# A two-layer cross-attention kernel on eight cores: new order of the first softmax, a three-pass output projection, shorter norms, gate rows moved, and the last output in two column halves

## The chip, the cores and the metric

The kernel runs on the eight cores of one Trainium2 chip. Each core takes 4 of the 32 sequences and does the same work on them, with no exchange between cores. The time is the device time of the slowest core in microseconds. The kernel before took 121.87 us, the median of three runs (121.76 to 122.12).

## The reference, cut to what matters

```python
# layer 0: one attention over 1500 memory rows of width 128, gate, rms norm
memory_proj = einsum('bme,de->bmd', memory, W_mem)                   # x: 32 x 56 x 256
attn = softmax(einsum('bnd,bmd->bnm', x, memory_proj) / sqrt(256))
context = einsum('bnm,bmd->bnd', attn, memory_proj)
gate = sigmoid(concat([x, context]) @ W_gate.T + b_gate)
x = rmsnorm(x + gate * context, norm_w)
# layer 1: 16 heads of 64 over the same rows; the mask leaves only keys of the last 375
q = layernorm(x) @ Wq / 8;  k, v = split(memory @ Wkv)
out = softmax(where(mask, q @ k.T, -big)) @ v
x = x + tanh(attn_gate) * (out @ Wo)
x = x + tanh(ff_gate) * (gelu(layernorm(x) @ W1) @ W2)               # exact gelu, W1: 256 x 1024
```

## The kernel before, in words

Each engine has its program written out by hand in one block, and semaphores tie them together; nothing is scheduled by a tool. The 4 sequences of a core are two halves `h` of two sequences `j`. A half is 128 rows (2 x 64, of which 56 are used).

**Layer 0.** Of half 0 the memory rows arrive in three chunks (`ctx_arrived`), are transposed on TensorE (`turn`, L912), copied out by VectorE and ScalarE (`turned_in`), multiplied with the query (`scores0`, L923), reduced and exponentiated (`maximum0`, `exp0_own`), transposed back (`probs0_T`) and multiplied with the memory rows (`contexts0`, L949). Then come `contexts0_T`, the gate and memory projections (`projections0`), `fuse` (L673), the statistics on VectorE and GpSimd (`moments`, `stats` L304), `hat` (L692), two transposes (`rows1`) and the query projection (`queries1`). `gate_rows` and `gate_bias` add the rows of x and the bias to the gate's sum in PSUM. `keep_busy` issues matmuls whose results nobody reads. Half 1 of layer 0 finishes inside the loop of layer 1.

**Layer 1.** The loop `fast` runs over 28 tiles `n` of 128 rows (head and position) against the last 375 keys. Per tile TensorE makes the scores in three passes, since every operand is split into a high and a low part of type float32r (`score_tile`, L1031, four tiles ahead), transposes the probabilities (`probs_T`) and after 2 or 3 tiles multiplies with the values (`attend`). VectorE masks (`masked`, L725), normalises (`normalise`, L736) and takes the low part (`probs_lo`, L742); ScalarE takes the exponential (L452) and the high part (L459). The lines `if n == ...` set after which tile each other piece is issued, on each engine apart.

**Output projection, second norm, feed-forward.** `attention_out` (L1084) is four float32 matmuls of 256 columns per call, `residual` and `moments` follow on VectorE, `stats2` (L319) on GpSimd, `hat2` (L754) on VectorE, `rows2` (L1093), `hidden` (L1097) and `feed_forward_out` (L1108) on TensorE. `last_stage` (L1208) orders what comes after the loop. `results` (L766) adds and SP stores each half with one DMA (L275).

## Time and profile before

| | us |
|---|---|
| median of the runs | 121.87 |
| time of the profiled execution | 121.73 |
| its span, slowest core (core 7) | 119.9 |
| its span, fastest core (core 5) | 118.2 |
| TensorE matmul busy | 111.6 (93%) |
| VectorE busy | 71.0 (59%) |
| ScalarE busy | 60.9 (51%) |
| GpSimd busy | 19.6 (16%) |

The profile follows one execution on the slowest core. Busy shares are means over stages with different limits. The granted TensorE clock is 1.00 throughout. A matmul of type float32 shows as two instructions, so x8 stands for four matmuls. The duration of one matmul includes its pipeline, so what it costs its queue is read from the distance of starts.

### The profile page before, as it was taken

Reading aid. Unit: us, or ns where it says so; the run is one execution under the profiler, and the core shown is the slowest. Engines: PE = TensorE matmul, PEld = TensorE weight load, DVE = VectorE, ACT = ScalarE, POOL = GpSimd, SP = SyncE. Lnnn points to the kernel's source line nnn. Section 1 sums busy time; section 2 is a strip of 40 time slices with the busy share of each in tenths; the row PEclk is TensorE's granted clock in tenths of the full one; section 3 lists DMA queues with packets and bytes.
Section 4 is the critical chain, followed back from the end, with each engine's and each line's share of the span. In section 5 each row is a group of like instructions: output and inputs, shape, how many; then the busy total and the mean of one; then the engine's idle time right before and its main releaser. Section 6 shows DMA issues by size and latency. Waiting matters only on the chain.

```text
span 119.9 us, 2322 instructions; the slowest of 8 cores (118.2 to 119.9 us)
## 1 busy us (share of the span) xinstructions
PE 111.6 (93%) x832; PEld 95.7 (80%) x832; DVE 71.0 (59%) x212; ACT 60.9 (51%) x153; POOL 19.6 (16%) x31
## 2 busy tenths in 40 slices
PE   6989799999999999799998999999999999997990
PEld 6854558448997778699988989999998897986980
DVE  0525367458087899987689899957869510033001
ACT  4001785124962956096696877669386521901210
POOL 3000052349970420500000000000002000020000
DMA  3799999999895000000460000000000000001001
GB/s 125 183 282 297 335 299 342 336 246 268 288 307 213 5 0 0 0 5 0 107 243 5 0 0 3 0 5 0 0 0 0 0 5 0 0 0 47 11 8 46
DMA packets 3346, 12.03 MB, mean 100 GB/s; under 512 B 381, under 2 KB 770, under 8 KB 2946
## 3 DMA queue, kind: packets, MB, share of 16 engines
q1 hardware_dynamic: 3320, 11.83, 32.0%
q8 instruction: 8, 0.13, 0.5%
q14 instruction: 8, 0.07, 0.2%
q10 hardware_dynamic: 10, 0.00, 0.0%
HBM read 11.57 MB, written 0.26 MB: 99 GB/s over the span
## 4 chain that ended last, share of the span: by engine, by line
PE 61%; DVE 19%; DMA 6%; issue 6%; ACT 3%; SPq 1%; POOL 1%; DVEq 1%; ACTq 0%; POOLq 0%
PE ps L1104 6%; PE ps L1013 6%; DMA pack<-in_gate_w 6%; PE ps L1112 6%; PE ps L1051 5%; PE ps L1088 4%; PE ps L1040 4%; PE ps L1064 3%; DVE ctxT L725 3%; PE ps L1080 3%; PE ps L1066 3%; PE ps L1065 3%; DVE q_lo L717 3%; PE ps L967 2%; PE ps L1042 2%
## 5 line engine op out<-in xcount | busy, mean ns | idle before, releaser
L452 ACT ACTIVATE ctxT<-ctxT,cmin 128x375 f32<-128x375 f32 x28 | 17.0, 607 | 5.2 <-DVE cmin L725 4.8
L742 DVE TENSOR_TENSOR pT_lo<-ps,pT_hi 125x384 fp32r<-125x384 f32 x28 | 15.5, 552 | 4.8 <-ACT pT_hi L459 4.6
L725 DVE CUSTOM_DVE_ANT_0 ctxT<-ps,mbias 128x375 f32<-128x375 f32 x28 | 15.1, 541 | 2.0 <-PE ps L1042 1.2
L459 ACT ACTIVATE pT_hi<-ps 125x384 fp32r<-125x384 f32 x28 | 13.6, 485 | 3.0 <-PE ps L1051 3.0
L1051 PE MATMUL ps<-ident,ctxT 128*125 128x128 f32 x84 | 13.8, 274 | 0.1
L1051 PEld LDWEIGHTS ps<-ident,ctxT 128*125 128x125 f32 x84 | 12.7, 186 | 0.8 <-DVE ctxT L736 0.7
L736 DVE TENSOR_SCALAR ctxT<-ctxT,rsum 128x375 f32<-128x375 f32 x28 | 12.6, 450 | 1.0
L1040 PE MATMUL ps<-cT_hi,q_hi 128*128 128x376 f32 x28 | 11.5, 412 | 0.8 <-DVE cmin L725 0.7
L1064 PE MATMUL ps<-pT_hi,cn_hi 125*128 125x256 f32 (+1 forms) x36 | 11.8, 328 | 0.0
L1065 PE MATMUL ps<-pT_lo,cn_hi 125*128 125x256 f32 (+1 forms) x36 | 10.8, 300 | 0.0
L1066 PE MATMUL ps<-pT_hi,cn_lo 125*128 125x256 f32 (+1 forms) x36 | 10.8, 300 | 0.0
L322 POOL TENSOR_SCALAR small<-mv 128x1 f32<-128x1 f32 x2 | 0.5, 228 | 55.4 <-DVE mv L690 55.4
L1042 PE MATMUL ps<-cT_hi,q_lo 128*128 128x376 f32 x28 | 9.3, 334 | 0.0
L1041 PE MATMUL ps<-cT_lo,q_hi 128*128 128x376 f32 x28 | 9.3, 333 | 0.0
L464 ACT ACTIVATE oT<-ps 128x256 f32<-128x256 f32 (+1 forms) x12 | 5.0, 419 | 8.3 <-PE ps L1066 8.2
L1104 PE MATMUL ps<-ffT,w_shared 128*128 128x112 f32 x64 | 7.8, 277 | 0.7 <-DVE ffT L705 0.7
L1104 PEld LDWEIGHTS ps<-ffT,w_shared 128*128 128x128 f32 x64 | 7.4, 192 | 1.1 <-issue 0.9
L1013 PE MATMUL ps<-lnT,w_shared 128*128 128x112 f32 x64 | 7.7, 276 | 0.2 <-ACT lnT L427 0.2
L1013 PEld LDWEIGHTS ps<-lnT,w_shared 128*128 128x128 f32 x64 | 7.4, 192 | 0.3 <-issue 0.3
L1088 PE MATMUL ps<-wo,vT 128*128 128x256 f32 x32 | 7.6, 380 | 0.0
L1112 PE MATMUL ps<-ctxT,vT 128*128 128x256 f32 x32 | 7.2, 380 | 0.0
L1064 PEld LDWEIGHTS ps<-pT_hi,cn_hi 125*128 125x128 f32 x36 | 6.8, 188 | 0.3 <-issue 0.2
(121 smaller groups left out, 207.8 us busy)
## 6 DMA issues: line engine op xcount, KB each, us to landing
ctx<-in_ctx SPq DMA_DIRECT2D x6, 512.0 KB, 14.4
ctxT<-in_ctxt SPq DMA_DIRECT2D x3, 500.0 KB, 12.9
w_shared<-in_wq SPq DMA_DIRECT2D x2, 512.0 KB, 15.1
wo<-in_wo SPq DMA_DIRECT2D x1, 1024.0 KB, 21.0
ctxT<-in_w SPq DMA_DIRECT2D x1, 1024.0 KB, 7.3
w_shared<-in_w SPq DMA_DIRECT2D x1, 1024.0 KB, 5.8
wkT<-in_wkt SPq DMA_DIRECT2D x1, 512.0 KB, 16.1
wv<-in_wv SPq DMA_DIRECT2D x1, 512.0 KB, 19.7
```

What stands on the lines that cost most here:

```text
L452: nc.scalar.activation(v, v, ACT.Exp, bias=cmin[:, n:n + 1], scale=-1.0, accum_out=sums[:, n:n + 1]).then_inc(a_exp, 1)
L459: nc.scalar.activation(pT_hi[0:KP, u % 2, :, cols], transposed(n), ACT.Copy).then_inc(a_pT, 1)
L725: v.tensor_tensor_reduce(out=sc[:, n % RING, :], in0=ps[:, SB[n % 2], ODD:ODD + CH], in1=mbias[:, b, :], scale=-1.0, scalar=-NEG, op0=ALU. ...
L742: v.tensor_tensor(pT_lo[0:KP, u % 2, :, cols], transposed(n), pT_hi[0:KP, u % 2, :, cols].bitcast(fp32), ALU.subtract).then_inc(v_pT, 1)
L1013: ins = mm(ps[:, QB[h][k], i * T:(i + 1) * T], wq[:, k, t, i * 128:(i + 1) * 128], lnT[:, t, :], start=(t == 0), stop=(t == DT - 1))
L1040: mm(bank, q_hi[:, b, cols], cT_hi[:, b, :], start=True, stop=False)
L1051: ins = tr(ps[0:KP, TBANK + n % TB, t * 128:(t + 1) * 128], sc[:, n % RING, t * KP:(t + 1) * KP], ident[:, :])
L1064: mm(ps[:, OB, 0:w], cn_hi[0:KP, b, t, :], hi, start=(t == 0), stop=False)
L1065: mm(ps[:, OB, 0:w], cn_hi[0:KP, b, t, :], lo, start=False, stop=False)
L1066: ins = mm(ps[:, OB, 0:w], cn_lo[0:KP, b, t, :], hi, start=False, stop=(t == KT - 1))
L1104: ins = mm(ps[:, W1B[h][k], i * T:(i + 1) * T], w1[:, t, f * 128:(f + 1) * 128], ffT[:, t, :], start=(t == 0), stop=(t == DT - 1))
L1112: ins = mm(ps[:, YB[h], 0:D], h1T[:, h, f].rearrange("p j s -> p (j s)"), w2[:, f, :], start=(f == 0), stop=(f == FT - 1))
```

## The change

1. **Order of the first softmax.** The first memory chunk is loaded with two DMAs, one per sequence, and each half of the first `turn` waits for its own. `turn(2)` writes banks 5 and 6 and is issued ahead of `probs0_T` of chunk 0. One warm-up matmul is added.
2. **Gate rows.** The two gate-row matmuls and the bias of half 1 leave the loop and stand around `rows1(0)`, where four of the five filler matmuls were. The bias is added in two float32r passes instead of one float32 matmul. Banks are renumbered for it.
3. **Norms.** The small additions before the powers move from GpSimd to VectorE. The two transposes of a norm signal one by one, so VectorE waits only for the first. In the loop, `rows1(1)`, its copies and `queries1(1, ...)` come one tile later, and the low parts of the queries are taken in two pieces after `masked`.
4. **Three passes.** `Wo` is split into high and low parts inside the loop, in four cuts of 512 columns: a ScalarE copy each and a GpSimd subtraction each. The values are split too: ScalarE writes the high part, VectorE the low part (`values_lo`). Each call of the output projection is then twelve float32r matmuls of 256 columns. GpSimd clears the pad columns of the shared buffer again.
5. **Last stage.** Two matmuls of `hidden(0, 1)` come first, the last of the eight of `feed_forward_out(0, ...)` comes after `rows2(1)`, and `results` of half 0 comes after the copy of those rows.
6. **Last output.** Half 1 of the output is made as two halves of 128 columns in two banks: 16 matmuls of 128 columns instead of 8 of 256, two additions and two stores.

```diff
@@ sync
-            load_ctx(0, 0)
+            for j in range(J):
+                load(ctx[:, 0, 0, j].rearrange("p t e -> p (t e)"), ctx_in[0, 0, :, j * 4 * E:(j + 1) * 4 * E],
+                     first_ctx[j])
...
+            sp.wait_ge(v_out, 1)
+            sp.dma_start(out[0], yd[:, 0, :]).then_inc(out_st, 16)
+            for c in range(2):
+                cols = slice(c * D // 2, (c + 1) * D // 2)
+                sp.wait_ge(v_out, 2 + c)
+                sp.dma_start(out[1][:, cols], yd[:, 1, cols]).then_inc(out_st, 16)
@@ gpsimd, stats(h)
-                pool.wait_ge(p_w, 4 * h + 1)
-                pool.wait_ge(v_bn, h + 1)
-                g.tensor_tensor(u, w, mv[:, h, 1:2], ALU.add).then_inc(p_w, 1)
-                pool.wait_ge(p_w, 4 * h + 2)
+                pool.wait_ge(v_u, h + 1)
                 g.tensor_tensor(r2, u, neg_half[:, :], ALU.pow).then_inc(p_r2, 1)
...
+            def out_weights_lo(k):
+                cut = slice(2 * k, 2 * k + 2)
+                pool.wait_ge(a_wo, k + 1)
+                g.tensor_tensor(wo_lo[:, cut, :], wo[:, cut, :], wo_hi[:, cut, :].bitcast(fp32),
+                                ALU.subtract).then_inc(p_wo, 1)
@@ scalar
+            def out_weights_hi(k):
...
+                nc.scalar.activation(wo_hi[:, 2 * k:2 * k + 2, :], wo[:, 2 * k:2 * k + 2, :], ACT.Copy).then_inc(a_wo, 1)
...
+                    elif n in (6, 10, 14, 16):
+                        out_weights_hi((6, 10, 14, 16).index(n))
@@ vector, moments
+                if layer:
+                    v.tensor_scalar(small[:, h, 5:6], mv[:, k, 1:2], EPS1, None, ALU.add).then_inc(v_u2, 1)
+                else:
+                    dve.wait_ge(p_w, h + 1)
+                    v.tensor_tensor(small[:, h, 1:2], small[:, h, 0:1], mv[:, k, 1:2], ALU.add).then_inc(v_u, 1)
...
+            def values_lo(h, k):
+                cut = slice(4 * k, 4 * k + 4)
+                dve.wait_ge(p_pad_lo, 1)
+                dve.wait_ge(a_v, 2 * h + k + 1)
+                v.tensor_tensor(vT_lo[:, h, cut, :, 0:S],
+                                ps[:, VB[h][k], 0:4 * T].rearrange("p (k j s) -> p k j s", k=4, j=J),
+                                vT_hi[:, h, cut, :, 0:S].bitcast(fp32), ALU.subtract).then_inc(v_v, 1)
...
                 residual(1)
                 hat2(1)
-                results(0)
                 rows2_in(1)
+                results0()
@@ tensor
+            def attention_out_split(h, k):
+                pe.wait_ge(p_wo, 4)
+                pe.wait_ge(v_v, 2 * h + (2 if h == 0 else k + 1))
+                for j in range(4 * k, 4 * k + 4):
+                    hi, lo = [x[:, h, j].rearrange("p j s -> p (j s)") for x in (vT_hi, vT_lo)]
+                    mm(ps[:, ATTB[h], 0:D], hi, wo_hi[:, j, :], start=(j == 0), stop=False)
+                    mm(ps[:, ATTB[h], 0:D], hi, wo_lo[:, j, :], start=False, stop=False)
+                    ins = mm(ps[:, ATTB[h], 0:D], lo, wo_hi[:, j, :], start=False, stop=(j == HP - 1))
...
+            def feed_forward_out1(c):
+                cols = slice(c * D // 2, (c + 1) * D // 2)
+                for f in range(FT):
+                    if f % 4 == 0:
+                        pe.wait_ge(a_gelu, 3 + f // 4)
+                    ins = mm(ps[:, YB[1] + c, 0:D // 2], h1T[:, 1, f].rearrange("p j s -> p (j s)"), w2[:, f, cols],
+                             start=(f == 0), stop=(f == FT - 1))
+                ins.then_inc(pe_y, 1)
...
@@ tensor, the order
-            def last_stage():
-                attention_out(1, 0)
+            def last_stage(project):
+                hidden(0, 1, (0,))
+                project(1, 0)
                 values(1, 1)
-                hidden(0, 1)
-                attention_out(1, 1)
-                feed_forward_out(0, 0)
-                feed_forward_out(0, 1)
+                hidden(0, 1, (1, 2, 3))
+                project(1, 1)
+                feed_forward_out(0, (0, 1, 2, 3))
+                feed_forward_out(0, (4, 5, 6))
                 rows2(1)
+                feed_forward_out(0, (7,))
                 hidden(1, 0)
                 hidden(1, 1)
-                feed_forward_out(1, 0)
-                feed_forward_out(1, 1)
+                feed_forward_out1(0)
+                feed_forward_out1(1)
...
             scores0(0, (0,))
             turn(1)
+            turn(2)
             probs0_T(0, (0,))
-            turn(2)
             scores0(0, (1, 2))
             contexts0(0, 0)
             probs0_T(0, (1, 2))
+            gate_rows(0, (0,))
             contexts0(0, 1)
             contexts0(0, 2)
-            gate_rows(0, (0,))
...
             scores0(1)
-            keep_busy(2, 3)
+            gate_rows(1, (0,))
+            gate_bias(1)
             rows1(0)
-            keep_busy(2, 2)
+            gate_rows(1, (1,))
+            keep_busy(2, 1)
             queries1(0, 0)
```

TensorE's queue in the first softmax. `ident,ctx` are the transposes of the memory chunks (`turn`), `ident,p` those of the probabilities (`probs0_T`), `ctxT,q0T` the scores, `ctx,p0T` the contexts. Before:

```order
L920 MATMUL ps<-ident,ctx 128x125 x8
L909 MATMUL ps<-pack 128x256 x2
L935 MATMUL ps<-ctxT,q0T 64x500 x2
L920 MATMUL ps<-ident,ctx 128x125 x8
L945 MATMUL ps<-ident,p 125x128 x4
L920 MATMUL ps<-ident,ctx 128x125 x8
L935 MATMUL ps<-ctxT,q0T 64x500 x4
L967 MATMUL ps<-ctx,p0T 64x128 x8
L945 MATMUL ps<-ident,p 125x128 x8
L967 MATMUL ps<-ctx,p0T 64x128 x16
L978 MATMUL ps<-pack 128x256
```

Now:

```order
L1002 MATMUL ps<-ident,ctx 128x125 x8
L986 MATMUL ps<-pack 128x256 x2
L1017 MATMUL ps<-ctxT,q0T 64x500 x2
L1002 MATMUL ps<-ident,ctx 128x125 x16
L1027 MATMUL ps<-ident,p 125x128 x4
L1017 MATMUL ps<-ctxT,q0T 64x500 x4
L1048 MATMUL ps<-ctx,p0T 64x128 x8
L1027 MATMUL ps<-ident,p 125x128 x8
L1059 MATMUL ps<-pack 128x256
L1048 MATMUL ps<-ctx,p0T 64x128 x16
```

The third chunk's transposes now stand directly behind the second's, and the first gate-row matmul ahead of the last sixteen context matmuls.

TensorE's queue at the end of the program, from the last four matmuls of `hidden(0, 1)` and the last projection on. `ffT,w_shared` is `hidden`, `wo,vT` the output projection, `ctxT,vT` the feed-forward output (its weights lie in the buffer ctxT), `ident,ya` the transposes of `rows2`. Before:

```order
L1104 MATMUL ps<-ffT,w_shared 128x112 x8
L1088 MATMUL ps<-wo,vT 128x256 x4
L1112 MATMUL ps<-ctxT,vT 128x256 x8
L1000 MATMUL ps<-ident,ya 128x128 x2
L1104 MATMUL ps<-ffT,w_shared 128x112 x16
L1112 MATMUL ps<-ctxT,vT 128x256 x8
```

Now, from the last of the four groups of three passes on:

```order
L1172 MATMUL ps<-halves_w,vT_hi 128x256
L1173 MATMUL ps<-halves_w,vT_hi 128x256
L1174 MATMUL ps<-halves_w 128x256
L1208 MATMUL ps<-ctxT,vT 128x256 x7
L1082 MATMUL ps<-ident,ya 128x128 x2
L1208 MATMUL ps<-ctxT,vT 128x256
L1199 MATMUL ps<-ffT,w_shared 128x112 x16
L1219 MATMUL ps<-ctxT,vT 128x128 x16
```

One feed-forward matmul now lies behind the transposes, and the last eight matmuls are sixteen of half the width.

GpSimd's queue inside the loop and behind it. Before:

```order
L309 TENSOR_SCALAR small<-ssq 128x1
L312 TENSOR_TENSOR small<-small,mv 128x1
L314 TENSOR_TENSOR small<-small,neg_half 128x1
L315 TENSOR_SCALAR small<-ssq 128x1
L317 TENSOR_TENSOR small<-small,neg_half 128x1
L322 TENSOR_SCALAR small<-mv 128x1
L324 TENSOR_TENSOR small<-small,neg_half 128x1
```

Now:

```order
L326 TENSOR_SCALAR small<-ssq 128x1
L327 TENSOR_SCALAR small<-ssq 128x1
L329 TENSOR_TENSOR small<-small,neg_half 128x1
L331 TENSOR_TENSOR small<-small,neg_half 128x1
L387 MEMSET vT_hi 128x32x8
L388 MEMSET halves_w 128x32x8
L365 TENSOR_TENSOR halves_w<-wo,halves_w 128x512 x4
L372 MEMSET vT 128x16x8
L336 TENSOR_TENSOR small<-small,neg_half 128x1
```

The small additions are gone, and four subtractions of 128x512 stand in the loop where the queue was empty.

## Rows read from the trace of the kernel before

**Rows 1.** The page: busy time of each engine on the slowest core.
```profile
PE 111.6 (93%) x832; PEld 95.7 (80%) x832; DVE 71.0 (59%) x212; ACT 60.9 (51%) x153; POOL 19.6 (16%) x31
```

**Rows 2.** Busy time by stage: stretch, its length, each engine's busy time, clock, DMA.
```profile
37.20:50.40 13.20, 12.06 (x93) 10.01 (x89) 11.76 (x38) 7.01 (x20) 3.57 (x6) 1.00 0.04 16
61.00:78.00 17.00, 16.39 (x128) 15.51 (x127) 15.93 (x51) 13.20 (x36) 0.00 (x0) 1.00 0.06 25
95.00:109.90 14.90, 14.20 (x109) 12.43 (x109) 2.85 (x7) 4.95 (x9) 0.78 (x2) 1.00 0.01 2
```

**Rows 3.** Timeline, first softmax: start, length, instruction, idle before and releaser.
```profile
9.35 0.73 PEld L909 LDWEIGHTS ps<-pack 128*128 128x128 f32 x4 [0.36 <-DMA pack<-in_gate_w]
13.66 1.02 PE L920 MATMUL ps<-ident,ctx 125*128 125x125 f32 x8
14.61 1.90 PE L935 MATMUL ps<-ctxT,q0T 128*64 128x500 f32 x8
17.27 0.68 ACT L392 ACTIVATE p<-ps,m 128x500 f32<-128x500 f32 x1
18.80 1.97 PE L967 MATMUL ps<-ctx,p0T 125*64 125x128 f32 x32
```

**Rows 4.** Timeline, the norm of half 0.
```profile
25.43 0.19 POOL L312 TENSOR_TENSOR small<-small,mv 128x1 f32<-128x1 f32 x1 [0.47 <-DVE mv L690]
25.70 0.55 POOL L314 TENSOR_TENSOR small<-small,neg_half 128x1 f32<-128x1 f32 x1
```

**Rows 5.** Timeline, TensorE at the norm of half 1.
```profile
50.42 0.20 PEld L1000 LDWEIGHTS ps<-ident,ya 128*128 128x128 f32 x2 [1.11 <-DVE ya L695]
```

**Rows 6.** Chain of waits in order of time: start, length, what.
```profile
51.03 0.17 PE ps L1041
...
51.38 0.33 PE ps L1051 x3
...
103.79 1.74 PE ps L1088 x8
...
109.91 3.80 PE ps L1104 x32
113.70 3.48 PE ps L1112 x16
```

**Rows 7.** Timeline, float32r matmuls of 256 columns, two neighbours.
```profile
54.31 0.28 PE L1065 MATMUL ps<-pT_lo,cn_hi 125*128 125x256 f32 x1
54.43 0.28 PE L1066 MATMUL ps<-pT_hi,cn_lo 125*128 125x256 f32 x1
```

**Rows 8.** VectorE's normalise in ns (min/median/max), then the timeline at two places.
```profile
L736 DVE TENSOR_SCALAR ctxT<-ctxT,rsum x28: 414/417/1343, 39.5 to 92.8; 128x375 f32<-128x375 f32 x28
...
40.66 1.94 POOL L301 TENSOR_TENSOR cn_lo<-ctx,cn_hi 125x768 fp32r<-125x768 f32 x1 [5.26 <-ACT cn_hi L383]
41.46 1.34 DVE L736 TENSOR_SCALAR ctxT<-ctxT,rsum 128x375 f32<-128x375 f32 x1
...
74.64 0.49 ACT L459 ACTIVATE pT_hi<-ps 125x384 fp32r<-125x384 f32 x1
...
76.78 0.42 DVE L736 TENSOR_SCALAR ctxT<-ctxT,rsum 128x375 f32<-128x375 f32 x1
```

**Rows 9.** Durations of neighbours: a low part of 448 columns, an addition of 128, the stores.
```profile
L717 DVE TENSOR_TENSOR q_lo<-ps,q_hi x8: 614/615/625, 34.0 to 69.6; 128x448 fp32r<-128x448 f32 x8
L655 DVE SCALAR_TENSOR_TENSOR c<-ps,wr,c x2: 350/350/351, 20.2 to 20.9; 128x128 f32<-128x128 f32 x2
DMA to landing us min/median/max: 1.8/2.1/2.4
```

**Rows 10.** Timeline, from the second norm of half 1 to the end.
```profile
107.90 0.41 DVE L757 TENSOR_SCALAR ya<-x,mv,small 128x256 f32<-128x256 f32 x1 [1.06 <-POOL small L324]
108.82 0.38 PE L1000 MATMUL ps<-ident,ya 128*128 128x128 f32 x2
117.21 0.48 DVE L768 SCALAR_TENSOR_TENSOR yd<-ps,gates,x 128x256 f32<-128x256 f32 x1 [7.41 <-PE ps L1112]
```

More of the change, by code:

```diff
@@ L91, in xattn_kernel @@
         wmz = sb("wmz", [128, 2, D])
+        halves_w = lent("halves_w", [128, 3 * HP * D], f32r)
+        wo_hi, wo_lo = [halves_w[:, k * HP * D:(k + 1) * HP * D].rearrange("p (j n) -> p j n", j=HP) for k in range(2)]
+        vT_lo = halves_w[:, 2 * HP * D:].rearrange("p (h k j s) -> p h k j s", h=HALVES, k=HP, j=J)
         ctx = sb("ctx", [128, HALVES, 3, J, 4, E])
@@ L272, in _ @@
             load(w1[:, :, :], w1_in_d, w1_in)
-            for h in range(HALVES):
-                sp.wait_ge(v_out, h + 1)
-                sp.dma_start(out[h], yd[:, h, :]).then_inc(out_st, 16)
-            sp.wait_ge(out_st, 16 * HALVES)
+            sp.wait_ge(v_out, 1)
[4 more added lines that the diff above has]
+                sp.dma_start(out[1][:, cols], yd[:, 1, cols]).then_inc(out_st, 16)
+            sp.wait_ge(out_st, 16 * 3)
         @block.gpsimd
@@ L360, in _ @@
                 stats(1)
+                pool.wait_ge(pe_c0, 4)
+                g.memset(vT_hi[:, :, :, :, S:SP].bitcast(fp32), 0.0)
+                g.memset(vT_lo[:, :, :, :, S:SP].bitcast(fp32), 0.0).then_inc(p_pad_lo, 1)
+                for k in range(4):
+                    out_weights_lo(k)
+                hidden_pad(0)
                 stats2(0)
+                hidden_pad(1)
                 stats2(1)
@@ L557, in _ @@
             nc.scalar.activation(first_exp[:, :], ones[:, 0:1], ACT.Exp)
+            nc.scalar.activation(ones_r[:, :], ones[:, :], ACT.Copy).then_inc(a_ones, 1)
+            act.wait_ge(bias_in, 16)
+            nc.scalar.activation(bgate_hi[:, :], bgate[:, :], ACT.Copy).then_inc(a_bhi, 1)
             act.wait_ge(v_flag, 1)
@@ L712, in rows_in, with queries_lo @@
                 scale_shift(lnT, HATB[h], lnq_g, lnq_b).then_inc(v_lnT, 1)
-            def queries_lo(h, k):
-                for r in range(2):
+            def queries_lo(h, k, rows=(0, 1)):
+                for r in rows:
                     dve.wait_ge(a_q, 4 * h + 2 * k + r + 1)
@@ L881, in _ @@
                 last_stage()
-            results(1)
+            results1(0)
+            results1(1)
         @block.tensor
@@ L1094, in rows2, with hidden, feed_forward_out @@
                 pe.wait_ge(v_hat2, h + 1)
-                rows_T(HATB2[h], h).then_inc(pe_hatT2, 1)
-            def hidden(h, k):
+                rows_T(HATB2[h], h, pe_hatT2)
+            def hidden(h, k, tiles=range(4)):
                 pe.wait_ge(w1_in, 16)
                 pe.wait_ge(v_ffT, h + 1)
-                pe.wait_ge(a_ffT, h + 1)
-                for i in range(4):
+                for i in tiles:
                     f = 4 * k + i
                     for t in range(DT):
+                        if i == 0 and t == 1:
+                            pe.wait_ge(a_ffT, h + 1)
                         ins = mm(ps[:, W1B[h][k], i * T:(i + 1) * T], w1[:, t, f * 128:(f + 1) * 128],
                                  ffT[:, t, :], start=(t == 0), stop=(t == DT - 1))
-                ins.then_inc(pe_h, 1)
-            def feed_forward_out(h, k):
+                if i == 3:
+                    ins.then_inc(pe_h, 1)
+            def feed_forward_out(h, fs):
                 pe.wait_ge(w2_in, 16)
-                pe.wait_ge(a_gelu, 2 * h + k + 1)
-                for f in range(4 * k, 4 * k + 4):
+                pe.wait_ge(a_gelu, 2 * h + fs[-1] // 4 + 1)
+                for f in fs:
                     ins = mm(ps[:, YB[h], 0:D], h1T[:, h, f].rearrange("p j s -> p (j s)"), w2[:, f, :],
                              start=(f == 0), stop=(f == FT - 1))
-                if k:
+                if fs[-1] == FT - 1:
                     ins.then_inc(pe_y, 1)
+            def feed_forward_out1(c):
+                cols = slice(c * D // 2, (c + 1) * D // 2)
+                for f in range(FT):
[4 more added lines that the diff above has]
+                ins.then_inc(pe_y, 1)
             def general_attention(h):
```

183 lines of the change are left out of this document (110 added, 73 removed).

## The prediction, made before the changed kernel ran

> **What bounds the kernel now.** I read the page first: TensorE is busy 93% of the span, VectorE 59% [rows 1]. That is a mean, so the table by stage came next [rows 2]. In the stretch 37.2 to 50.4 VectorE has 11.76 us of work in 13.2 and TensorE also waits. From 61 to 78 both are near full (16.39 and 15.93 of 17.0). From 95 to 109.9 TensorE is alone: 14.20 of 14.9, VectorE 2.85. So a matmul saved behind 95 counts in full, one saved in the loop counts only where VectorE has air, and new VectorE work costs most between 61 and 78. Ahead of 37 the timeline shows one dependent line of work [rows 3, 4]: load, transposes, scores, maximum, exponential, transposes, contexts, norm. It begins when a load lands: TensorE waited 0.36 us for the gate weights at 9.35. The cores' spans differ by 1.7 us (118.2 to 119.9, in the table), which is no property of the order of work.
>
> **The change, part by part.** The sum is made against the profiled execution, 121.73 us for a span of 119.9 on the slowest core. The median of the runs is 121.87, 0.14 above it, and I add that at the end.
>
> *First softmax.* In the row before, the transposes of chunk 2 start at 13.66 and the eight score instructions at 14.61 [rows 3]. With the transposes behind chunk 1's they run while ScalarE takes the exponential of chunk 0, where TensorE had nothing. The scores of chunks 1 and 2 then start about 0.9 us earlier. The last exponential (17.27) follows them, but now a gate-row matmul stands ahead of the contexts, where before it ran behind them in the shadow of VectorE's additions. A float32 matmul of 256 columns costs 1.74/4 = 0.43 us [rows 6]. The contexts, at 18.80 before [rows 3], then start by -0.9 + 0.43, which I take as -0.45 us. Bounds: the line starts at the gate weights, and the extra DMA is issued ahead of theirs, so their landing can slip and the gain can be 0; if the smaller first load also brings the start forward it is -0.9. The added warm-up matmul lies where TensorE waits for loads; I put it at nothing.
>
> *Norms.* Before, GpSimd's addition and the step to its power take 0.27 (25.43 to 25.70) [rows 4]. I estimate 0.19 for it on VectorE, right behind the aggregate, with one crossing between the engines as before: -0.08. VectorE's first copy no longer waits for the second transpose, and the query matmuls no longer wait for ScalarE's copy at their start: -0.15. Together -0.23 at half 0. The gate rows of half 1 take the place of fillers there, and cost nothing.
>
> *Loop, first part.* The gate rows and bias (three float32 matmuls of 0.43) leave a stretch that VectorE bounds [rows 2], so by themselves they give nothing there. What gives something is that `rows1(1)` comes a tile later: TensorE stood idle 1.11 us for the normalised rows [rows 5], and can now do the next tile's scores and transposes (3 x 0.17 + 0.33 = 0.84 [rows 6]) in that time. VectorE gains a small addition of about 0.17, and the wait for the queries' copies can take some back: -0.45. Bounds: 0, if VectorE is the limit after it too; -0.95.
>
> *Three passes.* Four float32 matmuls cost 1.74 us [rows 6]; float32r matmuls of 256 columns start 0.12 apart [rows 7], so twelve cost 1.43: -0.30 per call, four calls. VectorE gets four low parts of 0.615 us for it (448 columns, as in [rows 9]). The two calls in the loop are followed by a chain through VectorE (projection, norm, rows), so for both together I count only -0.1. The two calls in the last stage count in full, -0.6, less 0.1 because the second waits for ScalarE's copy and then the low part, about 1.5 us, against six `hidden` matmuls (1.43 us by the row of 3.80 for sixteen [rows 6]) that cover it: -0.5.
>
> *The split of Wo.* Four ScalarE copies (0.68 us each, as the activation of 500 columns [rows 3], hidden where ScalarE waits: it has 13.20 us of work in 17.0 [rows 2]) and four GpSimd subtractions. By 1.94 us for 768 columns [rows 8] one of 512 takes 1.29. GpSimd is free, but the trace shows a price on VectorE: of 28 normalise instructions 27 take about 0.42 us, and the one that was issued while GpSimd subtracted took 1.34 and ended 0.2 us after it [rows 8]. At tile 16 ScalarE's high part ends at 75.13; the copy would end at 75.8, the subtraction run from 75.9 to 77.2, and the normalise due at 76.78 [rows 8] wait 0.4 us. Tiles 10 and 14 look alike, tile 6 lies where VectorE waits anyway: 1.2 us in all, of which I count half, +0.6, since part falls into VectorE's waits. Bounds: 0, and 4 x 0.92 (the one stretch measured) = +3.7.
> The Trainium skill, "SBUF — State Buffer", section "Who interferes with whom", says that GpSimd and a VectorE instruction in a mode that uses both port pairs lock each other out for a whole instruction, and that the one issued second blocks. The long row agrees in direction. By that rule all four meetings could cost up to the whole subtraction; that is the second rival.
>
> *Last stage.* From the end of the projection (103.79 + 1.74 = 105.53 [rows 6]) to the end of `hat2` (108.31 [rows 10]) it is 2.8 us now; seven feed-forward matmuls of 0.43 cover 3.0, so the transposes needn't wait. The eighth now lies behind the transposes. Before, `hidden(1, 0)` began 1.09 us after they did (108.82 [rows 10] to 109.91 [rows 6]), also because VectorE first did the output addition of half 0. That wait becomes about 0.80 and holds the eighth matmul: -0.43 - 0.27 = -0.7.
>
> *Last output.* Eight matmuls of 256 columns cost 3.48; sixteen of 112 columns cost 3.80, 0.2375 each [rows 6]. Of 128 columns I take 0.24: 3.84, +0.36. Bounds: 0.217 (half of 0.434, +0) and 0.27 (0.2375 scaled by 128/112, +0.86). The last addition shrinks from 0.48 to 0.35 [rows 9, 10]: -0.13. The last store holds half as many bytes; the two stores before took 1.8 and 2.4 us to land [rows 9], their difference not being one of size, so I take no gain (-0.3 to +0.2). Sum +0.24.
>
> Sum: -0.45 - 0.23 - 0.45 - 0.1 - 0.5 + 0.6 - 0.7 + 0.24 = -1.59. That is 121.73 - 1.59 = 120.14, and with the 0.14 to the median 120.3 us.
>
> **The rivals.**
> *The loop takes the gains back.* VectorE is near its limit from 37 to 50 and 61 to 78 [rows 2], and an earlier TensorE only waits longer; the gate weights land later by what the new order saves. Then the softmax and first-loop terms vanish: -1.59 + 0.9 = -0.69, 121.2 us. For it: VectorE's 15.93 of 17.0. Against it: TensorE's share there is higher still.
> *GpSimd blocks VectorE (slower).* Place: tiles 6 to 18, where each subtraction meets a normalise. At 0.92 us each and no cover it is +3.7 in place of +0.6: 121.87 - 1.59 + 3.1 = 123.4 us. The other terms give 2.19, so it turns the sign where a subtraction costs over 0.55 us. For it: the row of 1.34, and 15.93 us of VectorE work in 17.0 [rows 2]. Against it: ScalarE's place in its tile puts the end of the subtraction near the start of the normalise.
> *More comes through.* The subtractions fall into VectorE's waits (-0.6) and halves of 128 columns cost TensorE nothing more, with the smaller last addition (-0.36): -2.55, 119.3 us. For it: the first term's reasoning is per instruction and leaves out what small waits vanish on the way. Against it: 0.2375 for 112 columns.
>
> **How the numbers follow.** Forecast 0.58, loop takes it back 0.15, GpSimd blocks 0.14, more comes through 0.13. The forecast's own range is 119.6 to 121.0. The range 119.0 to 121.9 holds the forecast and the first and third rival and leaves out most of the second. About 0.3%, 0.37 us, is what a measurement here can tell from no change. Faster: 0.58 + 0.13 + 0.12 of the 0.15 = 0.83; the same: 0.03 from that rival and 0.02 from the second = 0.05; slower: 0.12.
>
> **What would show it.** The contexts of chunk 1 start about 0.45 us earlier behind the gate weights' landing. TensorE has no wait above 0.3 us ahead of the `rows1(1)` transposes. Four GpSimd subtractions of about 1.2 us, and up to three normalise instructions of 0.6 to 0.9; if three or more exceed 1.0, the second rival holds. From the end of the loop to the start of `hidden(1, 0)` about 1.2 us less. The last sixteen matmuls last 3.84 us. I am wrong if the loop's part (37 to 95) doesn't shrink, or if the last sixteen cost above 4.34.

## The result, and the profile after

The changed kernel takes 122.44 us (median of 22 runs, 121.81 to 123.83), the kernel before 122.15 in the same comparison. The ratio is 1.0046, with a 95% interval of 1.0023 to 1.0068: slightly slower. I had said 120.3 and 119.0 to 121.9, so the forecast was wrong in size and in sign.

First the clock of each core, which [rows 1] and [rows 2] did not make me ask about. The view lists span and mean granted TensorE clock of each core of the changed kernel:

```profile
core 3: 120.7 us, clock 0.986
...
core 5: 118.5 us, clock 1.000
core 6: 118.3 us, clock 1.000
core 7: 120.1 us, clock 0.986
```

In the kernel before all eight cores of the profiled run had 1.000. Over 19 runs of the changed one (152 core spans), 66 cores are at 1.000, with a mean span of 118.7 us, and 86 at 0.984 to 0.986, with 120.1. The slowest core, which is the time, is one of the latter in 19 of 19. The page of the slowest core shows where (PE's busy share and the clock in 40 slices of 3 us):

```profile
PE   6999899999999959999966999999999899999992
...
PEclk9999999999999999999998699999999999999999
```

Two slices of TensorE at 6, where it has little to do, and right behind them clock digits of 8 and 6. The table by stage shows the same, with the columns of [rows 2] (core 3):

```profile
37.20:50.40 13.20, 11.59 (x93) 10.08 (x89) 12.34 (x40) 8.50 (x24) 3.92 (x7) 1.00 0.06 24
61.00:78.00 17.00, 14.89 (x112) 14.16 (x110) 13.98 (x44) 12.19 (x34) 2.73 (x3) 0.90 0.07 27
95.00:109.90 14.90, 14.82 (x125) 13.47 (x126) 5.21 (x13) 5.46 (x11) 0.76 (x2) 1.00 0.01 2
```

From 61 to 78 TensorE was busy 16.39 of 17.0 us before and is 14.89 now, at a mean clock of 0.90. From 95 on it has lost nothing. In steps of 2 us, core 3:

```profile
60.00:62.00 2.00, 2.00 (x18) 1.87 (x16) 1.40 (x4) 1.76 (x6) 0.00 (x0) 1.00 0.98 410
62.00:64.00 2.00, 0.17 (x2) 0.00 (x0) 1.96 (x7) 2.00 (x6) 0.15 (x1) 1.00 0.03 12
64.00:66.00 2.00, 1.71 (x9) 1.71 (x10) 1.97 (x5) 0.43 (x2) 1.13 (x1) 0.83 0.00 0
66.00:68.00 2.00, 2.00 (x8) 2.00 (x7) 0.76 (x4) 0.00 (x0) 0.00 (x0) 0.50 0.03 8
68.00:70.00 2.00, 2.00 (x19) 1.88 (x20) 0.75 (x2) 1.66 (x5) 0.00 (x0) 0.82 0.00 0
```

TensorE works 0.17 us between 62 and 64, and VectorE is full. Then the granted clock goes from the level of 2.4 GHz to that of 1.2 (the 0.50) and is back at about 69: eight matmuls between 66 and 68, where later slices have 15 to 26. What TensorE waited for stands in the timeline of that core:

```profile
61.15 0.55 DVE L779 CUSTOM_DVE_ANT_0 ctxT<-ps,mbias 128x375 f32<-128x375 f32 x1 [0.48 <-PE ps L1124]
...
61.63 0.62 DVE L771 TENSOR_TENSOR q_lo<-ps,q_hi 128x448 fp32r<-128x448 f32 x1
...
63.15 0.54 DVE L779 CUSTOM_DVE_ANT_0 ctxT<-ps,mbias 128x375 f32<-128x375 f32 x1
...
63.61 0.62 DVE L771 TENSOR_TENSOR q_lo<-ps,q_hi 128x448 fp32r<-128x448 f32 x1
...
64.29 0.19 PEld L1122 LDWEIGHTS ps<-cT_hi,q_hi 128*128 128x128 f32 x1 [2.30 <-DVE q_lo L771]
...
66.12 0.52 PE L1146 MATMUL ps<-pT_hi,cn_hi 125*128 125x384 f32 x1
```

The two low parts of the absorbed queries of half 1 (`queries_lo(1, 0)`, L771) stand behind `masked(12)` and `masked(13)` (L779) since the change; before, both stood ahead of `masked(12)`. The scores of tile 14 need both. So TensorE waits 2.30 us at L1122, where it waited 0.66 before, as the timeline of the kernel before shows (core 7):

```profile
61.65 1.16 DVE L717 TENSOR_TENSOR q_lo<-ps,q_hi 128x448 fp32r<-128x448 f32 x2 [0.23 <-ACT q_hi L447]
...
63.38 0.19 PEld L1040 LDWEIGHTS ps<-cT_hi,q_hi 128*128 128x128 f32 x1 [0.66 <-DVE q_lo L717]
```

The last row of the changed kernel's timeline shows the price of the clock: the same matmul of 384 columns is 0.52 long here and 0.33 at full clock.

For the point by point I cut the program at TensorE's landmarks (first instruction of each call, from its timeline; mean over the eight cores, us):

| stretch | before | changed | my terms |
|---|---|---|---|
| start to gate weights | 8.75 | 8.98 | 0 |
| gate weights to `rows1(0)` | 17.46 | 17.20 | -0.45 and -0.08 |
| `rows1(0)` to `rows1(1)` | 23.60 | 23.24 | -0.15 |
| `rows1(1)` to `absorb(1, 0)` | 9.48 | 9.07 | -0.45 |
| `absorb(1, 0)` to `absorb(1, 1)` | 7.05 | 8.58 at full clock, 10.15 on core 3 | none |
| `absorb(1, 1)` to `rows2(0)` | 25.84 | 26.00 at full clock | -0.1 and +0.6 |
| `rows2(0)` to `rows2(1)` | 16.06 | 15.06 | -0.5 and -0.43 |
| `rows2(1)` to `hidden(1, 0)` | 1.09 | 0.85 | -0.27 |
| `hidden(1, 0)` to last output | 3.63 | 3.63 | 0 |
| last output's matmuls | 3.63 | 3.75 | +0.36 |
| from their end to the span's end | 2.74 | 2.37 | -0.13 |

From `rows1(0)` to the end of the last output's matmuls each stretch is the same to 0.05 us on all cores at full clock. All but one together give about -2.1 us. The remaining one, without a term in my sum, costs 1.53 and, on the cores whose clock falls, 1.57 more. Of the 1.57 up to 0.3 comes back in the next stretch (25.69 in place of 26.00 on core 3), so the mean spans differ by 1.4.

On the chips of the experiments whole dies were often held at a lower clock, whatever the kernel; the medians below are of runs without that, and beside them stands the mean span of all cores at a granted clock of 0.999 or more ("full clock"), which for the kernel before is 119.2 to 119.3 us on all three chips.

Single falls of the clock are not the changed kernel's alone. On the chips of the experiments, of the core spans with a mean clock above 0.9, the kernel before has 31 of 224 below 0.99, and the kernel of run 1 with its edits (runs 1 and 4 to 11) 12 of 474. One of these was looked into (run 5); why the kernel before has more of them stays open.

### The profile page after: what moved, and what is told of

Read it like the earlier page. It is cut to its first block, busy times and chain, and to the rows that moved or that the text cites. A ratio compares the mean times of both kernels' runs of the same rounds, so it can differ in the third digit from the quotient of the medians.

```text
span 120.7 us, 2407 instructions; the slowest of 8 cores (118.3 to 120.7 us)
## 1 busy us (share of the span) xinstructions
PE 111.6 (92%) x858; PEld 97.4 (81%) x858; DVE 74.4 (62%) x221; ACT 63.0 (52%) x159; POOL 25.4 (21%) x36
## 4 chain that ended last, share of the span: by engine, by line
PE 80%; DVE 13%; issue 3%; ACT 1%; DVEq 0%; ACTq 0%
PE ps L1199 6%; PE ps L1095 6%; PE ps L1133 5%; PE ps L1122 5%; PE ps L1017 5%; PE ps L1048 4%; PE ps L1146 4%; PE ps L1148 4%; PE ps L1147 4%; PE ps L1108 4%; PE ps L969 3%; PE ps L1123 3%; PE ps L1162 3%; PE ps L1124 3%; PE ps L1219 3%
## 5 line engine op out<-in xcount | busy, mean ns | idle before, releaser
L779 DVE CUSTOM_DVE_ANT_0 ctxT<-ps,mbias 128x375 f32<-128x375 f32 x28 | 15.1, 542 | 2.4 <-PE ps L1124 2.0
L790 DVE TENSOR_SCALAR ctxT<-ctxT,rsum 128x375 f32<-128x375 f32 x28 | 13.2, 472 | 1.0
L1122 PE MATMUL ps<-cT_hi,q_hi 128*128 128x376 f32 x28 | 11.3, 404 | 2.2 <-DVE q_lo L771 2.1
L1146 PE MATMUL ps<-pT_hi,cn_hi 125*128 125x256 f32 (+1 forms) x36 | 12.3, 341 | 0.0
L1147 PE MATMUL ps<-pT_lo,cn_hi 125*128 125x256 f32 (+1 forms) x36 | 11.4, 316 | 0.0
L1148 PE MATMUL ps<-pT_hi,cn_lo 125*128 125x256 f32 (+1 forms) x36 | 11.4, 315 | 0.0
L365 POOL TENSOR_TENSOR halves_w<-wo,halves_w 128x512 fp32r<-128x512 f32 x4 | 5.1, 1284 | 24.1 <-ACT halves_w L512 24.1
L1122 PEld LDWEIGHTS ps<-cT_hi,q_hi 128*128 128x128 f32 x28 | 5.4, 193 | 3.8 <-DVE q_lo L771 2.3
L1148 PEld LDWEIGHTS ps<-pT_hi,cn_lo 125*128 125x128 f32 x36 | 7.2, 201 | 0.0
```

The lines of the kernel that those rows point to most:

```text
L779: v.tensor_tensor_reduce(out=sc[:, n % RING, :], in0=ps[:, SB[n % 2], ODD:ODD + CH], in1=mbias[:, b, :], scale=-1.0, scalar=-NEG, op0=ALU. ...
L790: v.tensor_scalar(p, p, rsum[:, n:n + 1], None, ALU.mult).then_inc(v_prob, 1)
L1122: mm(bank, q_hi[:, b, cols], cT_hi[:, b, :], start=True, stop=False)
L1146: mm(ps[:, OB, 0:w], cn_hi[0:KP, b, t, :], hi, start=(t == 0), stop=False)
L1147: mm(ps[:, OB, 0:w], cn_hi[0:KP, b, t, :], lo, start=False, stop=False)
L1148: ins = mm(ps[:, OB, 0:w], cn_lo[0:KP, b, t, :], hi, start=False, stop=(t == KT - 1))
```

## Experiments

**Theory A:** the place of the low parts makes TensorE wait, and the near-empty stretch is what the lower clock follows. **Rival B:** the clock falls for another reason (gate rows that left the loop), and the wait is paid back later. The second set prices the terms of my sum, each as an edit of the first run's kernel.

### 1. The low parts ahead of the mask again

```diff
+                    elif n == 8:
+                        queries_lo(1, 0)
                     elif n == 12:
                         queries_lo(1, 1)
...
                     if n + LEAD < TILES:
                         masked(n + LEAD)
-                    if n in (8, 9):
-                        queries_lo(1, 0, (n - 8,))
```

> The changed kernel with one thing put back: both low parts of the absorbed queries of heads 0 to 3 of half 1 (queries_lo(1, 0)) stand ahead of masked(12) again, as in the kernel before. Theory A (the placing of these low parts made TensorE wait 2.3 us for tile 14's queries, and that near-empty stretch is followed by 3.4 us at half the granted clock): the stretch from absorb(1, 0) to absorb(1, 1) is 7.0 us as before, not 8.6 or 10.1; all eight cores show a granted clock of 1.000; the time is 120.0 to 120.7, ratio to the kernel before 0.982 to 0.990. Rival B (the clock falls for another reason, such as the gate rows that left the loop, and the wait costs TensorE nothing in the end): cores at 0.986 stay as frequent (about half), time 121.5 to 122.3.

Measured: `absorb(1, 0)` to `absorb(1, 1)` 7.05 us on all cores; all cores at 1.000; 119.61 to 120.23 us, median 119.98. The ratio of 0.966 (0.959 to 0.973) flatters it, since the kernel before took 123.6 and more on that chip, with a fall of the clock on at least one core in each of these runs. Cores at full clock: 117.2 us (44 spans). The 2 us steps on core 3, to be held against those above:

```profile
60.00:62.00 2.00, 1.50 (x12) 1.34 (x11) 1.74 (x6) 1.72 (x6) 0.00 (x0) 1.00 0.37 156
62.00:64.00 2.00, 2.00 (x12) 1.98 (x13) 1.97 (x7) 2.00 (x6) 0.45 (x1) 1.00 0.00 0
64.00:66.00 2.00, 2.00 (x19) 1.88 (x19) 1.51 (x6) 1.23 (x4) 0.97 (x1) 1.00 0.03 8
66.00:68.00 2.00, 2.00 (x22) 1.89 (x21) 1.96 (x7) 1.99 (x6) 0.00 (x0) 1.00 0.00 0
```

and its timeline (core 2), both low parts in one row and the wait behind them:

```profile
60.88 1.16 DVE L771 TENSOR_TENSOR q_lo<-ps,q_hi 128x448 fp32r<-128x448 f32 x2 [0.23 <-ACT q_hi L479]
...
61.96 0.54 DVE L779 CUSTOM_DVE_ANT_0 ctxT<-ps,mbias 128x375 f32<-128x375 f32 x1
...
62.62 0.19 PEld L1122 LDWEIGHTS ps<-cT_hi,q_hi 128*128 128x128 f32 x1 [0.66 <-DVE q_lo L771]
```

A holds, B falls. Repeated on another chip beside edits 6 to 8:

> The same kernel as the run with the low parts ahead, on another chip beside the next three, which are edits of it. Theory A: all cores at a granted clock of 1.000, absorb(1, 0) to absorb(1, 1) 7.0 us, 119.6 to 120.4 us, ratio to the kernel before 0.979 to 0.987.

Measured: 119.58 to 119.80 and one of 121.30, median 119.80, against 121.62 to 121.95 for the kernel before there, in runs without a fall of the clock; ratio 0.987 (0.978 to 0.995). 7.05 us again, full clock on all cores of the profiled run, 117.3 us (42 spans). This version beats both kernels, by about 1.9 us on before.

### 2. Filler matmuls in the wait

```diff
                 for n in range(-LEAD, TILES):
+                    if n == 10:
+                        pe.wait_ge(v_s, 13)
+                        keep_busy(SB[0], 8)
                     if n + LEAD < TILES:
                         score_tile(n + LEAD)
```

> The changed kernel with eight plain 128-column matmuls of TensorE into the free score bank ahead of score_tile(14), where it waits for the low parts; the order of VectorE is not touched. Theory A: the wait of 2.3 us is filled with work that gives nothing, so the stretch from absorb(1, 0) to absorb(1, 1) stays about 8.6 us on every core, but the granted clock is 1.000 on all eight; the slowest core loses its 1.4 us: 121.0 to 121.5. Rival B (the clock doesn't depend on this wait): cores at 0.986 as often as without, 122.2 to 122.6.

Measured: 8.59 us for the stretch, on every core; no core at 0.986 in any run; 120.81 to 122.23, median 121.46, cores at full clock 118.8 us (51 spans). TensorE's timeline there (core 6):

```profile
62.75 1.95 PE L974 MATMUL ps<-yd 128*128 128x128 f32 x16
65.03 0.44 PE L1122 MATMUL ps<-cT_hi,q_hi 128*128 128x376 f32 x1 [0.33 <-DVE q_lo L771]
```

1.95 us of work whose result nobody reads, the scores no earlier, and no fall of the clock in the 40 core spans of these five runs, where 86 of 152 had it. This separates the two costs: the wait by itself is 118.8 - 117.2 = 1.6 us of span, and the clock is the rest of the way to 120.1. Of the rivals only A allows this.

### 3. The same placing in the kernel before

```diff
-                    elif n == 8:
-                        queries_lo(1, 0)
...
                     if n + LEAD < TILES:
                         masked(n + LEAD)
+                    if n in (8, 9):
+                        queries_lo(1, 0, (n - 8,))
```

> The kernel before with only this piece of the change: queries_lo(1, 0) row by row behind masked(12) and masked(13). Theory A, if the placing is enough by itself: absorb(1, 0) to absorb(1, 1) 8.6 us or, where the clock falls, about 10; some cores at 0.986; time 123.3 to 125, ratio 1.012 to 1.025. Rival B (it hurts only together with the gate rows that left the loop and the later rows1(1)): within 0.5 us of the kernel before, all cores at 1.000.

Measured: the median would rest on a single run (127.54 us, with one core at 0.973, where I expected 123.3 to 125), so I give no ratio. By cores: 16 at full clock with 120.9 us, 18 at 0.986 with 122.4, against 119.2. The stretch is 8.6 us on cores 3 and 7 and 10.13 to 10.16 on cores 0, 1, 2 and 6. Two steps of 2 us on core 1, then on core 3:

```profile
64.00:66.00 2.00, 0.93 (x7) 0.93 (x7) 1.96 (x7) 0.73 (x3) 0.00 (x0) 1.00 0.00 0
66.00:68.00 2.00, 2.00 (x9) 2.00 (x8) 1.05 (x5) 0.00 (x0) 0.00 (x0) 0.51 0.03 8
```

```profile
64.00:66.00 2.00, 0.10 (x1) 0.10 (x1) 1.96 (x7) 1.51 (x5) 0.00 (x0) 1.00 0.00 0
66.00:68.00 2.00, 2.00 (x13) 2.00 (x14) 1.88 (x6) 0.05 (x1) 0.00 (x0) 1.00 0.03 8
```

So the placing is enough, with nothing else of the change. The subtractions on GpSimd have no part in the 8.6 us, since this kernel has none. And the same wait of 2.3 us is followed by the lower clock on one core and not on the other; what decides between them no run here shows.

### 4. Both low parts behind masked(12) only

```diff
+                    if n == 8:
+                        queries_lo(1, 0)
```
(behind `masked(n + LEAD)`, in place of the two lines for n in (8, 9))

> As the run with the low parts ahead, with both low parts right behind masked(12), neither behind masked(13). It splits the move into its halves. If what costs is that a low part stands behind masked(13) and so behind TensorE's tile 13 and VectorE's work of the next tile, absorb(1, 0) to absorb(1, 1) stays within 0.6 us of 7.04 (masked(12), 0.63 us, stands ahead of the low parts, and its result is wanted sooner) and the clock stays 1.000: 119.8 to 120.4. If any low part behind a mask step is enough, the stretch is 8 us or more, and the clock falls on some cores.

Measured: 7.30 us, +0.25; clock 1.000 or 0.999 on all cores of the profiled run, median 120.35, cores at full clock 117.6. Standing behind one mask step costs 0.25; the remaining 1.28 of the 1.53 come with the second low part standing behind `masked(13)`, and so behind VectorE's work for the tile ahead of it (reciprocal, normalise, low part). In the changed kernel `masked(13)`, at 63.15, waits for nothing but its own queue.

### 5. The last output in one piece

```diff
-                feed_forward_out1(0)
-                feed_forward_out1(1)
+                feed_forward_out(1, (0, 1, 2, 3))
+                feed_forward_out(1, (4, 5, 6, 7))
```
(and one addition and one store of 256 columns)

> As the run with the low parts ahead, and the last output in one piece again: eight matmuls of 256 columns, one addition, one store. By the traces of before and after, the last sixteen matmuls cost 0.11 us more than eight (3.75 against 3.64) and from the last matmul's start to the end of the span it is 0.3 us less (2.4 against 2.7). If the halves give 0.2 us, this is 0.2 slower than the run with the low parts ahead; if my prediction of +0.24 for them was right, it is 0.24 faster.

Measured: matmuls 3.63 (3.75 with halves), from their end to the span's end 2.73 (2.37 with halves). The halves give 0.24 us; cores at full clock 117.6 against 117.2. My term was +0.24. The end of the changed kernel (core 3), to be held against the last row of [rows 10]:

```profile
118.33 0.35 DVE L837 SCALAR_TENSOR_TENSOR yd<-ps,gates,x 128x128 f32<-128x128 f32 x1 [1.44 <-PE ps L1219]
118.71 0.33 SPq L292 DMA_DIRECT2D out_rows<-yd  x1
```

And the last store of the kernel before (core 7):

```profile
117.72 0.34 SPq L275 DMA_DIRECT2D out_rows<-yd  x1
```

From the store's issue to the end of the span it is 120.7 - 118.71 = 2.0 us, where it was 119.9 - 117.72 = 2.2 before. So the smaller store gives about 0.2 as well, and the addition its 0.13.
One core of this run (core 5, 119.5 us) shows a mean clock of 0.986 for another reason. It waited 1.8 us for the first contexts, and the steps of 2 us read:

```profile
8.00:10.00 2.00, 0.88 (x5) 0.65 (x6) 0.39 (x1) 0.39 (x1) 0.00 (x0) 1.00 0.98 328
10.00:12.00 2.00, 2.00 (x8) 0.74 (x7) 0.72 (x2) 0.20 (x1) 0.00 (x0) 0.71 0.99 334
12.00:14.00 2.00, 2.00 (x8) 1.31 (x7) 0.68 (x1) 0.48 (x1) 0.00 (x0) 0.50 1.02 309
```

The same pattern, behind a wait for a load.

### 6. The first softmax in its old order

```diff
             turn(1)
-            turn(2)
             probs0_T(0, (0,))
+            turn(2)
...
-            gate_rows(0, (0,))
             contexts0(0, 1)
             contexts0(0, 2)
+            gate_rows(0, (0,))
```
(and ScalarE's part of `turned_in(2)` behind its `probs0_in(0, 0)` again)

> As the run with the low parts ahead, with the first softmax of half 0 in its old order on TensorE and ScalarE (transposes of chunk 2 behind those of the probabilities of chunk 0, the gate rows behind the contexts); the split first load stays. From the gate weights to rows1(0) the traces show 17.4 to 17.6 us before and 16.9 to 17.7, mean 17.2, after. My prediction's term: this is 0.45 us slower. By the traces: 0.3 us slower. If the order gives nothing because chunk 2's load ends the wait: no difference.

Measured: gate weights to `rows1(0)` 17.40 us (17.33 to 17.42 over the cores), against 17.13 to 17.39, in the mean 17.24, in the ten profiled runs with the new order and the split first load (single cores 16.8 to 18.5). The new order gives about 0.15 us, not 0.45. It brings scatter over the cores that the old one doesn't have, and what makes it stands ahead of the third chunk's transposes (changed kernel, core 0, where the stretch is 16.91, then core 3, where it is 17.70):

```profile
12.46 1.70 PEld L1002 LDWEIGHTS ps<-ident,ctx 125*128 125x128 f32 x16 [0.79 <-issue]
```

```profile
12.86 0.84 PEld L1002 LDWEIGHTS ps<-ident,ctx 125*128 125x128 f32 x8 [0.55 <-issue]
```

On core 0 the sixteen transposes of the second and third chunk run as one, and on core 3 TensorE waits 0.55 us between them. Over the 80 cores of the ten runs 19 have no such wait and take 16.8 to 16.9 us, which is 0.5 less than with the old order, as I had forecast. The wait is 0.35 us in the mean of all 80. On the 40 cores where it is over 0.3 us, it ends in every one 0.06 us behind the last landing of the third chunk's load, by the semaphore events of the traces. So the landing of the third chunk takes the gain back.

### 7. The last stage in its old order

```diff
-                hidden(0, 1, (0,))
                 project(1, 0)
                 values(1, 1)
-                hidden(0, 1, (1, 2, 3))
+                hidden(0, 1)
                 project(1, 1)
                 feed_forward_out(0, (0, 1, 2, 3))
-                feed_forward_out(0, (4, 5, 6))
+                feed_forward_out(0, (4, 5, 6, 7))
                 rows2(1)
-                feed_forward_out(0, (7,))
```

> As the run with the low parts ahead, with the last stage in its old order (the first hidden tile not ahead of the projection, the eighth feed-forward matmul ahead of the transposes). My prediction's term: 0.7 us slower. By the traces rows2(0) to rows2(1) is 1.0 us less after and the wait behind rows2(1) 0.24 less, 1.24 in all, of which the projections in three passes are 0.6 at most: 0.6 to 0.8 slower.

Measured: `rows2(0)` to `rows2(1)` 15.76 against 15.06, +0.70 on every core; the wait behind `rows2(1)` stays at 0.85. Cores at full clock 117.9 against 117.3. My term was -0.7. (This edit and the next together would be 1.16; before to changed is 1.00, so they overlap by 0.16.) Two things make the 0.70. One is the eighth feed-forward matmul. The other is that in this run TensorE waits for the low part of the values ahead of the last stage's first projection, where the changed kernel has the first matmuls of `hidden` (the weight loads stand idle 0.37 us there). And 0.24 more came from `rows2(1)` to `hidden(1, 0)`, which this edit doesn't take back, since it leaves VectorE's order alone. VectorE in the kernel before (core 7), then in this run (core 3):

```profile
109.02 0.48 DVE L768 SCALAR_TENSOR_TENSOR yd<-ps,gates,x 128x256 f32<-128x256 f32 x1 [0.71 <-PE ps L1112]
109.42 0.39 DVE L705 TENSOR_SCALAR ffT<-ps,pack 128x112 f32<-128x112 f32 x1
```

```profile
107.31 0.39 DVE L759 TENSOR_SCALAR ffT<-ps,pack 128x112 f32<-128x112 f32 x1 [0.95 <-PE ps L1082]
107.62 0.48 DVE L830 SCALAR_TENSOR_TENSOR yd<-ps,gates,x 128x256 f32<-128x256 f32 x1
```

The copy of the rows (`ffT`) no longer stands behind the output addition of half 0: it starts 0.31 us after the transposes (107.00) in place of 0.60 (108.82).

### 8. The output projection in float32

```diff
-                        attention_out_split(0, 0)
+                        attention_out(0, 0)
...
-                for k in range(4):
-                    out_weights_lo(k)
```
(and so in the other calls, with the high and low parts of Wo and of the values left out)

> As the run with the low parts ahead, with the output projection in float32 again: no high and low parts of Wo and of the values, no subtractions on GpSimd, four low parts less on VectorE. My prediction's terms are -0.1 - 0.5 for the three passes and +0.6 for the subtractions: no difference. If the subtractions cost next to nothing, as the stretch from absorb(1, 1) to rows2(0) suggests (25.8 before, 25.7 to 26.0 after), this is 0.5 us slower. If they block VectorE at every meeting (my second rival), this is faster.

Measured: `rows2(0)` to `rows2(1)` 15.52, +0.46, which is the three passes' gain in the last stage (my term 0.5); `absorb(1, 1)` to `rows2(0)` 26.05 against 25.99, so in the loop split and subtractions together give 0.06 where my terms said +0.5. Cores at full clock 117.8 against 117.3.

### 9. Each of GpSimd's subtractions twice

```diff
+                g.tensor_tensor(wo_lo[:, cut, :], wo[:, cut, :], wo_hi[:, cut, :].bitcast(fp32),
+                                ALU.subtract).then_inc(p_twice, 1)
+                pool.wait_ge(p_twice, k + 1)
                 g.tensor_tensor(wo_lo[:, cut, :], wo[:, cut, :], wo_hi[:, cut, :].bitcast(fp32),
```

> As the run with the low parts ahead, with each of GpSimd's four subtractions of Wo done twice in a row. It doubles the suspected cost. My prediction's +0.6 for four would make this 0.6 us slower; my second rival (0.9 each) 3.7 slower. By the trace of the run with the low parts ahead a normalise ends 0.2 us behind a subtraction that it meets, and only where it was issued early in it does that cost anything; subtractions that last 2.6 us then meet one normalise in full each time: absorb(1, 1) to rows2(0), 26.0 now, grows by 0 to 1.5 us. If it doesn't grow, VectorE's waits swallow them.

Measured: `absorb(1, 1)` to `rows2(0)` 25.99, as before the doubling; cores at full clock 117.2. The timeline (core 6, GpSimd first, then VectorE's normalise):

```profile
54.44 1.29 POOL L365 TENSOR_TENSOR halves_w<-wo,halves_w 128x512 fp32r<-128x512 f32 x1 [4.62 <-ACT halves_w L515]
55.80 1.27 POOL L368 TENSOR_TENSOR halves_w<-wo,halves_w 128x512 fp32r<-128x512 f32 x1
...
71.84 1.30 POOL L365 TENSOR_TENSOR halves_w<-wo,halves_w 128x512 fp32r<-128x512 f32 x1 [4.79 <-ACT halves_w L515]
...
55.96 1.32 DVE L793 TENSOR_SCALAR ctxT<-ctxT,rsum 128x375 f32<-128x375 f32 x1
...
72.94 0.42 DVE L793 TENSOR_SCALAR ctxT<-ctxT,rsum 128x375 f32<-128x375 f32 x1
```

Of eight subtractions one blocks a normalise: it is issued 0.16 us into the subtraction and ends 0.21 behind it. The one at 72.94 is issued 0.20 before a subtraction ends and takes its usual 0.42. The Trainium skill, "SBUF — State Buffer", section "Who interferes with whom", has the first one to issue hold the shared ports for its whole instruction. The first row agrees. The second was issued with 0.20 us of the subtraction left and paid nothing, so the block ends about 0.2 us ahead of the recorded end. By both rows the price is what is left of the subtraction at the meeting, less 0.2 us: 1.11 - 0.2 = 0.9, measured 1.32 - 0.42. The one that pays a full price lies at 56 us, where VectorE has room.

### 10. The first load in one piece

```diff
-            for j in range(J):
-                load(ctx[:, 0, 0, j].rearrange("p t e -> p (t e)"), ctx_in[0, 0, :, j * 4 * E:(j + 1) * 4 * E],
-                     first_ctx[j])
+            load_ctx(0, 0)
```

> As the run with the low parts ahead, with the first load of the contexts in one piece again (one transfer less ahead of the gate weights'). The gate weights' matmuls start at 7.7 to 9.4, mean 8.7, in the kernel before, and at 8.2 to 10.4, mean about 9.0, in the changed one and its edits. If the added transfer makes them land later, this run starts them at 8.7 in the mean and is 0.2 to 0.3 us faster; if it is scatter between launches, no difference, or slower because the first transposes wait for the whole chunk.

Measured: gate weights at 9.10 in the mean (8.36 to 9.76), no earlier than with two loads (8.77 to 9.12 in the other runs). Cores at full clock 117.1 (48 spans). So the added transfer is not what made the start 0.23 later in the changed kernel. The kernel before has 8.75 in its own profile and about 9.0 in that of run 3, which speaks for scatter between launches.

### 11. The gate rows of half 1 back in the loop

```diff
+                        gate_rows(1)
+                        gate_bias(1)
                         projections0(1)
```
(and plain fillers in their place ahead of the loop)

> As the run with the low parts ahead, with the gate rows and bias of half 1 back in the loop at tile 1 and plain filler matmuls in their old place. My prediction: by themselves they give nothing there, since VectorE bounds the stretch: rows1(0) to rows1(1) stays 23.2. If TensorE's time counts there, it grows by up to 1.3 us (three float32 matmuls of 0.43). The stretch was 23.6 in the kernel before.

Measured: `rows1(0)` to `rows1(1)` 23.42 against 23.23, +0.19; all 48 spans at full clock, also against rival B. Two matmuls of 0.43 and the two passes of the bias leave the loop, and 0.19 of their time is saved. That the rest is not saved fits a stretch in which VectorE sets the pace.

## Why the prediction was wrong, by its own steps

- **The step that failed is "Loop, first part".** Its rows looked at `rows1(1)`, and that much held: -0.41 for `rows1(1)` to `absorb(1, 0)` (I had -0.45), with a TensorE wait of 0.32 us left ahead of the transposes, where [rows 5] had 1.11. But the same diff moves `queries_lo(1, 0)` behind two mask steps, and I passed over it with "the wait for the queries' copies can take some back" and a bound of 0. What should have stood there: VectorE's queue from the first low part to the second (reciprocal, normalise, low part of the probabilities, mask step: 2.0 us from 61.63 to 63.61), and TensorE's tile 14 behind the second. That is +1.53 us (runs 1, 3), against a bound of 0.
- **The clock was missing from sum and rivals.** I treated TensorE's time as work over a fixed clock and an idle stretch as worth its length. Here the idle stretch is followed on 86 of 152 core spans by one at the lower clock (65 to 69 us on core 3), worth 1.57 there and 1.4 in the span, and since the time is that of the slowest of eight cores it is paid in all of 19 runs (run 2 removes this part alone).
- **The split of Wo** was sized at +0.6 and costs nothing to measure (runs 8, 9). I had a normalise wait 0.4 us for a subtraction at three of the four tiles; it meets the last 0.2 us of it at two and pays nothing. In the changed kernel one is held for 1.00 us in place of 0.42 (at 64.34 on core 3); no wait of TensorE follows it, and run 3, without subtractions, has the same 8.6 us for that stretch. From `absorb(1, 1)` to `rows2(0)` it is 0.15 more than before, and run 8 shows that this isn't the split's; what it is stays open. The rival in which GpSimd blocks VectorE fell with it: the outcome was on its side, its mechanism was not the cause.
- **First softmax:** about -0.15 in place of -0.45 (run 6), inside its bounds. The -0.45 took the third chunk as landed when its turn comes. Where it had landed the order gives 0.5; the wait for it, 0.35 us in the mean of all cores, takes most of that back. On the profiled core, with 0.55 us of that wait, the contexts of chunk 1 even start 9.72 us behind the gate weights, where it was 9.45.
- **Norms:** `rows1(0)` to the query matmuls is 0.93 in place of 1.06, -0.13 for the -0.15. Before it, addition to power step now takes 0.24 us, against 0.27 [rows 4]: next to nothing of the -0.08. The gate rows, which I had at nothing, give 0.2 (run 11).
- **Three passes:** 0.46 in the last stage for 0.5 (run 8). **Last stage:** I had 0.43 from the matmul and 0.27 from the wait. TensorE's order gave 0.70 ahead of `rows2(1)` (run 7) in place of the 0.43, and VectorE's order 0.24 behind it in place of the 0.27, so the whole is 0.94 for my 0.7. That run 7 by itself measures my 0.7 is chance. Left out was that the first matmuls of `hidden` cover a wait.
- **Last output:** -0.24 in place of +0.24 (run 5; my two parts, +0.36 and -0.13, give 0.23). The matmuls cost 0.12, below my 0.36. My 0.2375 divided a row's whole length by its sixteen matmuls of 112 columns, but by their starts they lie 0.224 us apart, and those of 128 columns lie 0.224 apart too. That is hardly more than half of the 0.432 for 256 columns. The store of half the bytes landed earlier, which I had put at nothing.

Where the one placing is undone, the kernel takes 119.8 to 120.0 us (run 1), which is 0.3 to 0.5 below my forecast: the split and the last output more than pay for the softmax. Both are what the rival "more comes through" (119.3) had named, the last output in part for the reason it gave (the other part, the earlier landing of the store, it had not named). The rival "the loop takes the gains back" would have given 121.2 by earlier work that ends in a longer wait; that isn't what happened either, since the gains of other steps all stayed.

## What to carry to other kernels

Read every instruction of a diff that changes its place in a queue, the small ones too, and ask who waits for it: two subtractions of 0.62 us each, moved behind the mask steps of two tiles, cost more than the rest of a large change gave. An idle stretch of TensorE can cost about twice the time that it adds (here 1.5 us of wait and 1.4 of clock), so look at the granted clock behind each one, on every core and not on the slowest alone, and if the wait can't be removed put filler matmuls in a free bank into it. Price a meeting of GpSimd and VectorE by where in the instruction it falls; doubling the suspect is a quick test.
